# The feed-forward's up projection as one fp32 product instead of three fp32r products

### Which function is being tuned?

```python
h = shift_token(x)                       # x: tokens x 128
mu = h.mean(-1, keepdims=True)
var = h.var(-1, keepdims=True)
h = (h - mu) / jnp.sqrt(var + 1e-05) * lg + lb
h = h @ w1 + b1                          # 128 -> 2 * 341: the up projection
a, g = jnp.split(h, 2, axis=-1)
h = a * jax.nn.gelu(g, approximate=False)
x = x + h @ w2 + b2                      # 341 -> 128: the down projection
```

### Which lines change?

Each of the six products of a unit's up projection becomes one plain fp32 matmul, of `w1f` (w1 * ln_g, fp32) with `crstd` itself. The steps `c_hi`, `c_lo` and `w1_lo` are gone from the lists of ScalarE, VectorE and GpSimd; `w1_hi` is now `w1_fold`, the same operation with an fp32 output. The order of all other steps, the engines they run on and the PSUM banks stay.

```diff
-        w1_hi = sb("w1_hi_t", [128, DEPTH, 2 * HID], F32R)
-        w1_lo = sb("w1_lo_t", [128, DEPTH, 2 * HID], F32R)
+        w1f = sb("w1f", [128, DEPTH, 2 * HID])
-        f_hi = sb("f_hi_t", [128, 2, L], F32R)
-        f_lo = sb("f_lo_t", [128, 2, L], F32R)
...
             def c_up(u, k):
 
                 take_bank(f"c_up{k}", u)
-                pe.wait_ge(sig["c_lo"], u + 1)
-                pe.wait_ge(sig["w1_lo"], u // SEQS + 1)
-                (lo, m), l, p = CHUNKS[k], u // SEQS, u % 2
+                pe.wait_ge(sig["c_xn"], u + 1)
+                pe.wait_ge(sig["w1_fold"], u // SEQS + 1)
+                (lo, m), l, b = CHUNKS[k], u // SEQS, u % SEQS
                 for value in range(2):
                     o = slice((1 - value) * HID + lo, (1 - value) * HID + lo + m)
                     dst = ps[0:m, bank_of[f"c_up{k}", u], value * L:value * L + L]
-                    mm(dst, w1_lo[:, l, o], f_hi[:, p, :], start=True, stop=False)
-                    mm(dst, w1_hi[:, l, o], f_lo[:, p, :], start=False, stop=False)
-                    last = mm(dst, w1_hi[:, l, o], f_hi[:, p, :], start=False, stop=True)
+                    last = mm(dst, w1f[:, l, o], crstd[:, b, :], start=True, stop=True)
                 last.then_inc(sig[f"c_up{k}"], 1)
...
-            def c_high(u):
-                act.wait_ge(sig["c_xn"], u + 1)
-                if u >= 2:
-                    for k in range(3):
-                        act.wait_ge(sig[f"c_up{k}"], u - 1)
-                f(f_hi[:, u % 2, :], crstd[:, u % SEQS, :], ACT.Copy).then_inc(sig["c_hi"], 1)
...
-            def c_low(u):
-                dve.wait_ge(sig["c_hi"], u + 1)
-                v.tensor_tensor(f_lo[:, u % 2, :], crstd[:, u % SEQS, :], f_hi[:, u % 2, :].bitcast(F32), ALU.subtract)\
-                    .then_inc(sig["c_lo"], 1)
-
-            def w1_low(l):
-                dve.wait_ge(sig["w1_hi"], l + 1)
-                v.scalar_tensor_tensor(w1_lo[:, l, :], w1s[:, l, :], vec[:, V_LN_G + l:V_LN_G + l + 1],
-                                       w1_hi[:, l, :].bitcast(F32), ALU.mult, ALU.subtract).then_inc(sig["w1_lo"], 1)
```

More of the change, by code:

```diff
@@ L85 @@
         table_gelu.0 b_tanh.1 b_gate.1 b_tanh.2 b_dt.1 b_sq2.0 b_decay.1 b_gate.2 b_dt.2 b_decay.2 table_exp.0
-        b_ln2.0 b_rstd2.0 b_sq1.1 b_xs.1 b_hB.0 b_ln1.1 h_hi.0 w1_hi.0 b_rstd1.1 wq_hi.1 qk_sq0.0 b_sq1.2 b_xs.2
+        b_ln2.0 b_rstd2.0 b_sq1.1 b_xs.1 b_hB.0 b_ln1.1 h_hi.0 w1_fold.0 b_rstd1.1 wq_hi.1 qk_sq0.0 b_sq1.2 b_xs.2
         qk_sq1.0 b_sq2.1 b_ln1.2 b_rstd1.2 b_ln2.1 b_rstd2.1 table_gelu.0 b_tanh.3 b_hB.1 b_dt.3 h_hi.1
         b_decay.3 b_gate.3 table_exp.0 qk_ln1.0 qk_ln0.0 qk_r1.0 qk_r0.0 b_xs.3 qk_sq1.1 v_sb0.0 qk_sq0.1
-        b_sq2.2 w1_hi.1 b_ln2.2 b_rstd2.2 v_sb1.0 v_sb0.1 b_sq1.3 qT1.0 kT0.0 kT1.0 b_hB.2 b_ln1.3 b_rstd1.3
+        b_sq2.2 w1_fold.1 b_ln2.2 b_rstd2.2 v_sb1.0 v_sb0.1 b_sq1.3 qT1.0 kT0.0 kT1.0 b_hB.2 b_ln1.3 b_rstd1.3
         h_hi.2 qT0.0 qk_ln0.1 qk_ln1.1 qk_r0.1 qk_r1.1 s_exp1.0 qk_sq0.2 v_sb1.1 s_exp0.0 qk_sq1.2 b_sq2.3
@@ L92 @@
         oT1.0 s_exp0.1 qk_sq1.3 s_exp1.1 qk_sq0.3 kT1.2 v_sb0.2 pT00.1 qT0.2 qk_ln1.3 c_sq.0 pT01.1 pT10.1
-        c_ln.0 qk_r1.3 c_rstd.0 kT0.2 qT1.2 qk_ln0.3 qk_r0.3 pT11.1 oT0.1 c_hi.0 s_exp1.2 s_exp0.2 table_gelu.0
+        c_ln.0 qk_r1.3 c_rstd.0 kT0.2 qT1.2 qk_ln0.3 qk_r0.3 pT11.1 oT0.1 s_exp1.2 s_exp0.2 table_gelu.0
         c_gelu1.0 c_gelu0.0 qT0.3 c_gelu2.0 c_sq.1 table_exp.0 c_ln.1 c_rstd.1 s_exp1.3 s_exp0.3 qk_sq1.4
         qk_sq0.4 oT0.2 v_sb1.4 table_gelu.0 c_gelu0.1 c_gelu2.1 c_gelu1.1 c_sq.2 pT00.3 pT10.3 table_exp.0
-        c_ln.2 qk_ln1.4 pT11.3 qk_ln0.4 pT01.3 c_rstd.2 h_hi.5 qk_r0.4 qk_r1.4 oT0.3 oT1.3 c_hi.2 qk_sq1.5
+        c_ln.2 qk_ln1.4 pT11.3 qk_ln0.4 pT01.3 c_rstd.2 h_hi.5 qk_r0.4 qk_r1.4 oT0.3 oT1.3 qk_sq1.5
         qk_sq0.5 v_sb0.4 table_gelu.0 c_gelu0.2 c_gelu2.2 v_sb0.5 c_gelu1.2 c_sq.3 table_exp.0 c_ln.3 c_rstd.3
@@ L101 @@
         qk_r1.7 qT1.6 c_sq.4 kT0.6 c_ln.4 qk_ln0.7 c_rstd.4 qk_r0.7 pT11.5 pT10.5 oT0.5 kT1.6 s_exp0.6 kT0.7
-        s_exp1.6 qT1.7 kT1.7 c_sq.5 c_hi.4 s_exp0.7 c_ln.5 c_rstd.5 pT11.6 s_exp1.7 table_gelu.0 c_gelu0.4
+        s_exp1.6 qT1.7 kT1.7 c_sq.5 s_exp0.7 c_ln.5 c_rstd.5 pT11.6 s_exp1.7 table_gelu.0 c_gelu0.4
         c_gelu1.4 v_sb0.7 pT00.7 pT01.7 pT10.7 c_sq.6 c_gelu2.4 table_exp.0 c_ln.6 oT0.7 c_rstd.6 table_gelu.0
-        c_gelu2.5 c_hi.6 c_gelu1.5 c_gelu0.5 c_sq.7 table_exp.0 c_ln.7 c_rstd.7 table_gelu.0 c_gelu0.6 c_gelu1.6
-        c_hi.7 c_gelu2.6 c_gelu1.7 c_gelu0.7 c_gelu2.7""",
+        c_gelu2.5 c_gelu1.5 c_gelu0.5 c_sq.7 table_exp.0 c_ln.7 c_rstd.7 table_gelu.0 c_gelu0.6 c_gelu1.6
+        c_gelu2.6 c_gelu1.7 c_gelu0.7 c_gelu2.7""",
     "vector": """
@@ L110 @@
         b_w.2 b_scan.2 b1_set.0 h_lo.0 b_g.2 b_h.3 b_xn1.1 b_x1.1 rot_u0.0 rot_w0.0 rot_u1.0 rot_w1.0 b_xn2.1
-        qk_ss0.0 qk_ss1.0 b_xn1.2 b_w.3 h_lo.1 b_a.3 qk_clip0.0 qk_clip1.0 w1_lo.0 b_scan.3 qk_na0.0 qk_na1.0
+        qk_ss0.0 qk_ss1.0 b_xn1.2 b_w.3 h_lo.1 b_a.3 qk_clip0.0 qk_clip1.0 b_scan.3 qk_na0.0 qk_na1.0
         b_g.3 qk_nb0.0 qk_nb1.0 b1_set.1 qk_nc0.0 qk_nc1.0 b_x1.2 rot_u1.1 rot_w1.1 rot_u0.1 rot_w0.1 qk_ss1.1
         b_xn2.2 qk_ss0.1 qk_clip1.1 rot1.1 qk_clip0.1 s_max1.0 b_xn1.3 qk_na0.1 qk_na1.1 qk_nb0.1 b_x1.3
-        qk_nc0.1 qk_nb1.1 w1_lo.1 qk_nc1.1 k_unit0.1 s_max0.0 s_rec1.0 rot_u0.2 rot_w0.2 qk_ss0.2 s_rec0.0
+        qk_nc0.1 qk_nb1.1 qk_nc1.1 k_unit0.1 s_max0.0 s_rec1.0 rot_u0.2 rot_w0.2 qk_ss0.2 s_rec0.0
         qk_clip0.2 kT0.1 qk_ss1.2 rot_u1.2 qk_clip1.2 rot0.2 qk_na0.2 b_xn2.3 qk_nb0.2 rot_w1.2 qk_nc0.2
@@ L119 @@
         kT0.3 s_rec1.2 s_norm1.2 x_attn.1 v_sb1.3 pT10.2 kT1.3 c_act0.0 c_act1.0 s_rec0.2 c_act2.0 v_sb0.3
-        s_max1.3 pT11.2 c_z.1 x_ffn.0 h_hi.4 s_max0.3 pT01.2 pT00.2 c_na.1 c_nb.1 c_xn.1 c_hi.1 s_rec1.3
+        s_max1.3 pT11.2 c_z.1 x_ffn.0 h_hi.4 s_max0.3 pT01.2 pT00.2 c_na.1 c_nb.1 c_xn.1 s_rec1.3
         s_rec0.3 oT1.2 qk_ss1.4 rot_u1.4 qk_ss0.4 x_attn.2 c_act0.1 c_act2.1 c_act1.1 qk_clip0.4 rot_w1.4
         qk_clip1.4 rot_u0.4 rot_w0.4 x_ffn.1 c_na.2 h_lo.5 qk_na0.4 c_z.2 c_nb.2 qk_na1.4 qk_nb0.4 c_xn.2
-        qk_nb1.4 qk_nc0.4 rot0.4 qk_nc1.4 c_lo.2 rot_u1.5 rot_w1.5 rot_u0.5 x_attn.3 rot_w0.5 qk_ss0.5 c_act0.2
-        c_act1.2 c_act2.2 qk_ss1.5 c_na.3 c_z.3 c_nb.3 qk_clip1.5 c_xn.3 qk_clip0.5 c_hi.3 c_lo.3 x_ffn.2
+        qk_nb1.4 qk_nc0.4 rot0.4 qk_nc1.4 rot_u1.5 rot_w1.5 rot_u0.5 x_attn.3 rot_w0.5 qk_ss0.5 c_act0.2
+        c_act1.2 c_act2.2 qk_ss1.5 c_na.3 c_z.3 c_nb.3 qk_clip1.5 c_xn.3 qk_clip0.5 x_ffn.2
         qk_na0.5 v_sb1.5 s_max0.4 h_hi.6 qk_na1.5 c_act2.3 c_act0.3 qk_nb1.5 qk_nc1.5 c_act1.3 qk_nb0.5 qk_nc0.5
@@ L130 @@
         c_na.4 qk_nc0.7 s_max0.6 oT1.5 s_max1.6 qT0.7 c_nb.4 s_rec0.6 x_attn.5 c_z.4 c_xn.4 s_rec1.6 s_max0.7
-        pT01.6 v_sb1.7 pT00.6 c_lo.4 s_max1.7 c_na.5 pT10.6 oT0.6 s_rec0.7 s_norm0.7 oT1.6 s_rec1.7 c_nb.5
-        s_norm1.7 c_act1.4 c_z.5 x_attn.6 c_xn.5 pT11.7 c_hi.5 c_lo.5 c_act0.4 oT1.7 c_na.6 c_z.6 c_nb.6 c_xn.6
-        c_act2.4 x_attn.7 c_act0.5 c_act2.5 c_act1.5 c_na.7 c_z.7 c_nb.7 x_ffn.4 c_xn.7 c_act0.6 c_act1.6 c_lo.7
+        pT01.6 v_sb1.7 pT00.6 s_max1.7 c_na.5 pT10.6 oT0.6 s_rec0.7 s_norm0.7 oT1.6 s_rec1.7 c_nb.5
+        s_norm1.7 c_act1.4 c_z.5 x_attn.6 c_xn.5 pT11.7 c_act0.4 oT1.7 c_na.6 c_z.6 c_nb.6 c_xn.6
+        c_act2.4 x_attn.7 c_act0.5 c_act2.5 c_act1.5 c_na.7 c_z.7 c_nb.7 x_ffn.4 c_xn.7 c_act0.6 c_act1.6
         x_ffn.5 o_comp.0 c_act2.6 o_comp.1 c_act1.7 c_act0.7 c_act2.7 x_ffn.6 o_comp.2 x_ffn.7 o_comp.3""",
@@ L137 @@
         rot0.1 h_lo.2 k_unit1.1 q_unit1.1 s_norm1.0 q_unit0.1 s_norm0.0 k_unit0.2 h_lo.3 rot1.2 k_unit1.2
-        s_norm0.1 s_norm1.1 q_unit1.2 rot0.3 k_unit0.3 c_lo.0 q_unit0.3 k_unit1.3 s_norm0.2 h_lo.4 rot_set.1
-        c_lo.1 s_norm0.3 s_norm1.3 rot1.4 k_unit1.4 k_unit0.4 q_unit1.4 q_unit0.4 rot1.5 rot0.5 h_lo.6 q_unit0.5
+        s_norm0.1 s_norm1.1 q_unit1.2 rot0.3 k_unit0.3 q_unit0.3 k_unit1.3 s_norm0.2 h_lo.4 rot_set.1
+        s_norm0.3 s_norm1.3 rot1.4 k_unit1.4 k_unit0.4 q_unit1.4 q_unit0.4 rot1.5 rot0.5 h_lo.6 q_unit0.5
         k_unit1.5 s_norm0.4 h_lo.7 s_norm1.4 rot1.6 rot0.6 s_norm0.5 q_unit0.6 k_unit0.6 q_unit1.6 k_unit1.6
-        s_norm1.5 k_unit0.7 q_unit0.7 k_unit1.7 q_unit1.7 s_norm0.6 s_norm1.6 c_lo.6""",
+        s_norm1.5 k_unit0.7 q_unit0.7 k_unit1.7 q_unit1.7 s_norm0.6 s_norm1.6 """,
 }
@@ L757, in wq_high, with w1_folded @@
                 f(wq_hi[:, l, :], wq[:], ACT.Copy).then_inc(sig["wq_hi"], 1)
-            def w1_high(l):
+            def w1_folded(l):
                 act.wait_ge(sig["b1_mm"], l + 1)
-                f(w1_hi[:, l, :], w1s[:, l, :], ACT.Copy, scale=vec[:, V_LN_G + l:V_LN_G + l + 1]).then_inc(sig["w1_hi"], 1)
+                f(w1f[:, l, :], w1s[:, l, :], ACT.Copy, scale=vec[:, V_LN_G + l:V_LN_G + l + 1]).then_inc(sig["w1_fold"], 1)
             def h_high(u):
@@ L804, in gelu @@
                     .then_inc(sig[f"c_gelu{k}"], 1)
```

(12 more changed lines are left out.)

### What does the profiler show before the change?

One profiled execution on the slowest core, in us unless ns is written; L12 is line 12 of the kernel. 1 busy time (PEld: TensorE's weight loads), 2 busy tenths in 40 slices (PEclk: granted clock), 3 DMA queues, 4 the chain that ended last, 5 costly groups with the idle time before them and its releaser, 6 DMA issues.

```text
span 215.6 us, 5478 instructions; the slowest of 8 cores (213.0 to 215.6 us)
## 1 busy us (share of the span) xinstructions
PE 197.1 (91%) x1866; PEld 148.0 (69%) x1866; DVE 179.1 (83%) x394; ACT 175.4 (81%) x513; POOL 92.8 (43%) x79
## 2 busy tenths in 40 slices
PE   6897788888779999999999999998899999999992
PEld 6584576666557678776877877765677777877761
DVE  1677766899999999989788999899899778785594
ACT  4368978999999889598797879898986997978840
POOL 0001068739293768333472297176596552001000
PEclk9999958999999999999999999999999999999999
DMA  4979140002020002001000020200000200020011
GB/s 131 218 180 293 60 146 5 0 0 49 3 49 5 2 0 52 5 0 44 12 2 0 3 49 0 52 2 3 2 3 5 47 5 0 3 49 3 0 49 51
DMA packets 5277, 8.50 MB, mean 39 GB/s; under 512 B 1025, under 2 KB 2946, under 8 KB 5250
## 3 DMA queue, kind: packets, MB, share of 16 engines
q1 hardware_dynamic: 5106, 7.76, 13.6%
q10 hardware_dynamic: 144, 0.39, 0.5%
HBM read 5.53 MB, written 0.52 MB: 28 GB/s over the span
## 4 chain that ended last, share of the span: by engine, by line
PE 71%; ACT 14%; DVE 7%; issue 4%; DMA 2%; DVEq 0%; SPq 0%; ACTq 0%
PE ps L542 7%; PE ps L507 6%; PE ps L498 6%; PE ps L468 6%; PE ps L591 4%; PE ps L523 4%; PE ps L566 3%; PE ps L446 3%; PE ps L481 3%; ACT prob L738 2%; PE ps L527 2%; PE ps L448 2%; PE ps L567 2%; PE ps L568 2%; PE ps L447 2%
## 5 line engine op out<-in xcount | busy, mean ns | idle before, releaser
L738 ACT ACTIVATE prob<-ps,nmax 128x128 f32<-128x128 f32 x128 | 45.0, 382 | 3.4 <-PE ps L507 2.1
L1267 POOL TENSOR_TENSOR qk_u<-qk_u,rn 128x512 f32<-128x512 f32 x27 | 28.4, 1074 | 28.2 <-DVE rn L1050 28.2
L1271 POOL TENSOR_TENSOR prob<-prob,lrec 128x1024 f32<-128x1024 f32 x13 | 24.6, 1897 | 10.8 <-DVE lrec L1071 10.7
L738 ACT ACTIVATION_READ_ACCUMULATOR prob<-ps,nmax 128x1 f32 x128 | 28.5, 223 | 0.0
L1259 POOL TENSOR_TENSOR qk_u<-qk_u,qk_w 128x1024 f32<-128x1024 f32 x10 | 23.7, 2376 | 6.9 <-DVE qk_w L1102 6.9
L1064 DVE TENSOR_REDUCE nmax<-ps 128x8 f32<-128x1024 f32 x16 | 19.5, 1218 | 3.4 <-PE ps L498 3.4
L1090 DVE TENSOR_TENSOR qk_u<-ps,rot 128x1024 f32<-128x1024 f32 x16 | 19.5, 1217 | 2.9 <-ACT qk_sq L684 2.8
L1102 DVE TENSOR_TENSOR qk_w<-ps,rot 128x512 f32<-128x512 f32 x32 | 20.4, 680 | 0.0
L468 PE MATMUL ps<-idf,qk_u 128*128 128x128 f32 x128 | 18.1, 276 | 1.4 <-DVE qk_w L1102 0.8
L1032 DVE TENSOR_REDUCE ss<-qk_sq 128x16 f32<-128x1024 f32 x16 | 19.2, 1204 | 0.1
L684 ACT ACTIVATE qk_sq<-ps 128x1024 f32<-128x1024 f32 x16 | 16.5, 1044 | 3.0 <-PE ps L448 3.0
(11 more groups left out here) (151 smaller groups left out, 519.0 us busy)
## 6 DMA issues: line engine op xcount, KB each, us to landing
V<-V SPq DMA_DIRECT2D x16, 128.0 KB, 2.3
wq<-in_wqkv SPq DMA_DIRECT2D x2, 768.0 KB, 7.1
w1s<-in_w SPq DMA_DIRECT2D x2, 341.0 KB, 13.0
x_row<-in_x SPq DMA_DIRECT2D x4, 128.0 KB, 4.7
X<-in_xT SPq DMA_DIRECT2D x1, 512.0 KB, 7.3
wos<-in_wo SPq DMA_DIRECT2D x1, 512.0 KB, 11.7
outT<-X SPq DMA_DIRECT2D x4, 128.0 KB, 2.2
wmods<-in_wmod ACTq DMA_DIRECT2D x1, 384.0 KB, 3.7
```

Of the source, the lines that this page charges most:

```text
L738: last = f(prob[:, t, h, :], ps[:, bank_of[f"s_mm{t}", u] + h // 4, o], ACT.Exp, bias=nmax[:, t, h:h + 1], accum_out=lsum[:, t, h:h + 1])
L1267: g.tensor_tensor(x, x, r, ALU.mult).then_inc(sig[f"{'qk'[which]}_unit{t}"], 1)
L1271: g.tensor_tensor(prob[:, t], prob[:, t], lrec[:, t, :].unsqueeze(2).broadcast_to([128, HEADS, 128]), ALU.mult).then_inc(sig[f"s_norm{t}"], 1)
```

### How long did it take before?

| what | value |
| --- | --- |
| time, median of 3 runs | 216.65 us (215.82 to 217.52) |
| the profiled execution | 217.34 us; span of its slowest core 215.6 us (cores 213.0 to 215.6) |
| TensorE (PE) busy | 197.1 us, 91% |
| VectorE (DVE) busy | 179.1 us, 83% |
| ScalarE (ACT) busy | 175.4 us, 81% |
| GpSimd (POOL) busy | 92.8 us, 43% |
| the chain that ended last | PE 71%, ACT 14%, DVE 7%, issue 4%, DMA 2% |
| up projection, lines 566 / 567 / 568 | 15.0 / 13.5 / 13.5 us busy, 48 matmuls each |

### What happened to the run time?

The kernel now needs 1.6% more time.

The kernel after takes 220.06 us (median of 4 runs, 219.88 to 220.83) against 216.81 us before (median of 4), a ratio of 1.016 with a 95% interval of 1.011 to 1.021: slower by 3.25 us. The profiled execution took 219.88 us, the span of its slowest core was 217.8 us (cores 216.0 to 217.8; before 213.0 to 215.6). TensorE is busy for 200.5 us (before 197.1), VectorE for 175.6 (179.1), ScalarE for 174.2 (175.4), GpSimd for 90.7 (92.8).

The account below looks back on a forecast made before the run. TensorE was taken to set the pace from 90 to 135 us and from 180 to about 206 us, VectorE from 45 to 90 us; 216.65 + 3.4 - 1.1 - 0.4 = 218.55, say 218.5 us, range 216.4 to 220.5.

Parts of the forecast that it names:

- Price of a product: Up projection on TensorE: three fp32r parts cost about 0.35 us, a plain product 0.43 us, dearer by about 0.08 us.
- How much of it lies on the path: Up projections of eight units: 3.9 us dearer in all, about 3.4 us of it on the path.
- The last unit's projection costs next to nothing: End of the kernel: the last unit's projection runs beside VectorE work, so only about 3.4 of 3.9 us count.
- 1.1 us back from the two low parts of w1: At 44 and 58 us: two w1_lo of 0.92 us go from VectorE; 1.84 us if alone there, counted as 1.1 us.
- VectorE sets the pace from 45 to 90 us: From 45 to 90 us VectorE is the full engine, busy for 44.84 of 45.00 us, and sets the pace.
- ScalarE is close behind: From 45 to 90 us ScalarE is busy for 40.79 of 45.00 us, so 1.1 us counted instead of 1.84 us.
- 0.4 us back from lighter queues: Input split under a full TensorE: its removal frees queue slots on VectorE, ScalarE and GpSimd, worth 0.4 us.
- Three roundings of the input: Split of the input: only five f_lo of 0.42 us placed on VectorE, the rest on ScalarE and GpSimd.
- a time within 1%: Whole kernel: time within 1% of before, chance 0.47, against 0.43 for slower by over 1%.

### Why was the prediction right in direction and 1.6 us short?

The main cause of the slowdown is TensorE's time for the up projection: with only the matmuls exchanged, and every split still computed, the kernel took 220.38 us, a ratio of 1.0141 (1.0122 to 1.0160), as much as the whole change (220.06 us, 1.016, 1.011 to 1.021). With the splits gone and three fp32r matmuls kept it took 217.83 us, a ratio of 1.0033 (1.0009 to 1.0058), and 137.74 us from unit 0's output projection to the end against 137.68 us before: the removed work on the other engines was worth nothing.

- **Price of a product: right.** I had taken 0.35 us for three fp32r matmuls and 0.43 us for a plain one of 256 columns, 0.08 us more. In the chains, two products between the same neighbours went from 0.70 to 0.86 us. The Trainium skill, page "FP8 and Floating Point Precision", section "TensorE Precision Notes", says that true FP32 makes "4 passes through PE array (H*H + H*L + L*H + L*L)". The trace agrees roughly: a plain product, two records, takes 0.43 us where one fp32r matmul adds 0.12 us, some 3.6 times. The sum of three fp32r products has no low by low, so the count alone would give 4/3; the measured price is 0.86/0.70 = 1.23 times, a little under it.
- **How much of it lies on the path: right, a little large.** I put 3.4 us there, seven units of eight. Measured from unit 0's output projection to the end it was 3.13 us: 1.82 us for units 0 to 3, 1.31 us after. With plain products in layer 0 alone the loss was 1.75 us by unit 4 and no more after it, so the loss adds up unit by unit.
- **The last unit's projection costs next to nothing: right.** It was said to run beside VectorE's work of the end. In the chains the time from the start of unit 5's down projection to the end of the last VectorE operation is 212.72 - 204.65 = 8.07 us before and 215.00 - 206.84 = 8.16 us after, although the six products between grew by some 0.5 us. The room is used up by that: before, the chain of this stretch ran through VectorE, and after, it runs through these products, 2.79 us from 208.30 us on.
- **1.1 us back from the two low parts of w1: wrong, it was 0.** The step that failed is the reading that VectorE sets the pace from 45 to 90 us because it is busy for 44.84 of 45.00 us, and that a 0.92 us operation that is a piece of the chain comes off. The same steps came no earlier: from ScalarE's table load at about 39 us to TensorE's first transpose of q or k it is 10.73 us before and after, and from there to unit 0's output projection 28.1 us (medians of the cores). VectorE's busy time fell to 43.94 us, and the rest became waits. That ScalarE is close behind was right, but it is so close that at the first low part at most 0.16 us could come off, as shown below.
- **0.4 us back from lighter queues: wrong, also 0.** Those operations ran under a full TensorE, which is busy for 45.00 of 45.00 us from 90 to 135 us after as before. (Three roundings of the input, 0.29 us each, also ran on VectorE, where I had put them on ScalarE and GpSimd.)

So the forecast of 218.5 us took 1.5 us off, and the kernel lost the 3.1 us with nothing in return. I held a time within 1% to be slightly likelier than a slower one; with the return left out the same rows would have given 220 us. That this meets the measured 220.06 us so closely is partly luck: 3.4 us is 0.3 us more than was lost on the path, and the kernel before, measured again beside the kernel after, took 0.16 us more (216.81 us).

The failed step can be seen on VectorE. Its timeline before, around the second low part (start, length, line; an idle time before an operation and its releaser would stand in brackets):

```profile
57.79 0.92 DVE L957 SCALAR_TENSOR_TENSOR w_lo_t<-w1s,vec,w_hi_t 128x682 fp32r<-128x682 f32 x1
58.63 0.17 DVE L1050 SCALAR_TENSOR_TENSOR rn<-nwt,rn 128x16 f32<-128x16 f32 x1
58.72 0.68 DVE L1118 TENSOR_TENSOR qk_u<-qk_u,rn 128x512 f32<-128x512 f32 x1
59.32 1.22 DVE L1064 TENSOR_REDUCE nmax<-ps 128x8 f32<-128x1024 f32 x1
60.45 0.19 DVE L1071 RECIPROCAL lrec<-lsum 128x8 f32<-128x8 f32 x1
60.71 1.23 DVE L1090 TENSOR_TENSOR qk_u<-ps,rot 128x1024 f32<-128x1024 f32 x1
```

And after, on a core that reaches the steps of this stretch about 0.9 us earlier because of its earlier start:

```profile
56.92 0.17 DVE L1025 SCALAR_TENSOR_TENSOR rn<-nwt,rn 128x16 f32<-128x16 f32 x1
57.03 0.69 DVE L1093 TENSOR_TENSOR qk_u<-qk_u,rn 128x512 f32<-128x512 f32 x1
57.64 1.22 DVE L1039 TENSOR_REDUCE nmax<-ps 128x8 f32<-128x1024 f32 x1
58.77 0.19 DVE L1046 RECIPROCAL lrec<-lsum 128x8 f32<-128x8 f32 x1
59.85 1.22 DVE L1065 TENSOR_TENSOR qk_u<-ps,rot 128x1024 f32<-128x1024 f32 x1 [0.89 <-ACT qk_sq L679]
```

The rotation of the next unit starts at 60.71 us before and at 59.85 us after, 0.86 us earlier, which is the lead of that core (its output projection of unit 0 comes 0.86 us earlier too) and no more. In between VectorE ran 0.82 us ahead (its reciprocal starts at 58.77 us against 60.45 us) and then waited 0.89 us for ScalarE's squares, which wait for TensorE's q and k. In the trace before, the operation had just filled that wait, so the queue looked full without being late. VectorE's waits from 44 to 89 us after the change are these two, where there were none in the same stretch before (what waited for whom, us in total, times, longest):

```profile
DVE qk_u L1065 <- ACT qk_sq L679: 0.9, 1, 0.9
DVE nwt L1016 <- ACT rn L710: 0.6, 1, 0.6
```

The first low part, at 44.14 us, was the piece of the chain. The step that counts behind it, the first Newton step of unit 0 (`nwt`), needs an operation of ScalarE too (`rn`). Before, in the order VectorE, ScalarE, VectorE:

```profile
44.98 0.68 DVE L1006 TENSOR_TENSOR_SCAN work<-work 128x256 f32<-128x256 f32 x1
44.91 0.51 ACT L715 ACTIVATE rn<-lnss,biases 128x16 f32<-128x16 f32 x2
45.58 0.23 DVE L1041 TENSOR_TENSOR nwt<-ss,rn 128x16 f32<-128x16 f32 x2
```

And after, with two later operations of the chain of waits, a square on ScalarE and the variance product on TensorE that needs it:

```profile
43.29 0.69 DVE L981 TENSOR_TENSOR_SCAN work<-work 128x256 f32<-128x256 f32 x1
44.03 0.51 ACT L710 ACTIVATE rn<-lnss,biases 128x16 f32<-128x16 f32 x2
44.57 0.26 DVE L1016 TENSOR_TENSOR nwt<-ss,rn 128x16 f32<-128x16 f32 x2 [0.58 <-ACT rn L710]
47.17 0.40 ACT L627 ACTIVATE work<-ps 128x256 f32<-128x256 f32 x1
47.71 0.67 PE L415 MATMUL ps<-work,avg 128*128 128x256 f32 x2 [0.17 <-ACT work L627]
```

Before, `rn` ended at 45.42 us, 0.16 us ahead of the Newton step, so no more than that could come off. From ScalarE's table load to the Newton step it is 6.48 us before and 6.35 us after (medians of the cores), 0.13 us less, and this too is gone at the first transpose. After the change the chain of waits runs through ScalarE in place of VectorE, from a table load at 42.48 us to the square that ends at 47.57 us. So by the traces ScalarE's queue was the limit just behind VectorE's at the first low part.

ScalarE's two folds of w1, 0.87 us each, are not what made it so: with them moved to GpSimd as well, the kernel took 220.60 us, a ratio of 1.0158 (1.0143 to 1.0173), and ScalarE waited 0.85 us for TensorE where the second had stood. Neither lies between the table load at about 39 us and that square, where ScalarE is busy for 9.27 of 9.35 us. No run shortened that stretch, so whether the first low part would pay with less work there on ScalarE stays open; so does what a shorter handover at the second would bring.

The Trainium skill, page "Perfetto Trace Analysis", section "Identifying the Most-Contended Engine", takes the engine of highest occupancy for the most contended one, to be improved first. In this stretch the measurement says otherwise: VectorE, the fullest at 44.84 of 45.00 us, was given 1.84 us less to do between 44 and 59 us, and the steps behind came no earlier.

### What carries over to other kernels?

Price a change of number format by what one product adds to the chain, and count the products on the path: here 0.08 us on each of 48, of which nearly all but the last unit's counted. The work on other engines that made a product cheaper on a full TensorE was free here, as it fitted in waits for other engines, and taking it away brought nothing. A queue without idle time, even with its operation on the chain, is a limit only if the operation behind it would find its input ready; look at what the next operations wait for on the other engines before counting the time as gained.

### What did the runs show of the hardware?

A plain fp32 product with 85 output rows costs as much as one with 128: two of 85 are 0.86 us in the chain after (at 97.26 us), as two of 128 are (at 202.21 us). The fold of w1 over 128x682 elements, 0.87 us on ScalarE, takes 2.0 to 2.4 us on GpSimd by the profile.
